# A feed-forward stage of eight token groups, written without a loop and in another order

## The edit

`token_stage`, its loop and `end_round` give way to `last_stage`, a straight program over m = 0 to 7. On TensorE the order becomes: transposes and first products of group m + 1, then second products of group m. Transposes and first products share four "side" banks in rotation. `gT` and `g2T` have two buffers each, `X` four. The narrow products of all four token tiles stand together behind the second products. Semaphores count up over the whole stage. `x` of the first group is loaded ahead of the weights, which come in two pieces; later groups are loaded as their buffers are stored. DVE works on `norm(m + 1)`, `result(m - 1)`, `squares(m + 1)` in this order, and `result` goes operation by operation over the four tiles.

```diff
-            token_stage(nc, (ps, ident, ones, ffn_w, eps), "c", x2d, out, wd=wd)
+            last_stage(nc, (ps, ident, ones, ffn_w, eps), x2d, out, wd)
...
+        gT = sb("gT", [P, 2, FC, MACRO])
+        g2T = sb("g2T", [P, 2, FC, MACRO])
...
+            load(0)
+            sp.dma_start(ffn_w[:, 0:cut], wd[:, 0:cut]).then_inc(s["ffn_w"][0], 16)
+            load(1)
+            sp.dma_start(ffn_w[:, cut:FFN_W], wd[:, cut:FFN_W]).then_inc(s["ffn_w"][1], 16)
+            for m in range(2, XB):
+                load(m)
+            for m in range(M):
+                b, tok = where(m)
+                sp.wait_ge(s["res"], (m + 1) * TT)
+                sp.dma_start(out_d[b, tok].rearrange("(t p) d -> p t d", p=P), X[:, m % XB]).then_inc(
+                    s["stored"][m % XB], 16)
+                if 1 <= m and m - 1 + XB < M:
+                    sp.wait_ge(s["stored"][(m - 1) % XB], 16 * ((m - 1) // XB + 1))
+                    load(m - 1 + XB)
...
+        def _(pe):
+            def side_bank(i):
+                if i >= 4:
+                    pe.wait_ge(s["side_out"], i - 3)
+                return ps[4 + i % 4]
+            def turn(m):
+                pe.wait_ge(s["xn"], (m + 1) * TT)
+                for c in range(DC):
+                    bank = side_bank(m * USES + c)
+                    for t in range(TT):
+                        last = nc.tensor.transpose(bank[:, t * P:(t + 1) * P], xn[:, t, c * P:(c + 1) * P], ident[:])
+                    last.then_inc(s["side"], 1)
+            def up(m):
+                pe.wait_ge(s["side_out"], m * USES + DC)
+                for h in range(FC):
+                    bank = side_bank(m * USES + DC + h)
+                    for c in range(DC):
+                        last = nc.tensor.matmul(bank[:], Wfc[:, c, h * P:(h + 1) * P], xnT[:, c, :], start=(c == 0),
+                                                stop=(c == DC - 1))
+                    last.then_inc(s["side"], 1)
+            def down(m):
+                pe.wait_ge(s["side_out"], (m + 1) * USES)
+                for t in range(TT):
+                    if m >= 1:
+                        pe.wait_ge(s["taken"], (m - 1) * TT + t + 1)
+                    for h in range(FC):
+                        nc.tensor.matmul(ps[t][:, 0:DIM + 1], gT[:, m % 2, h, t * P:(t + 1) * P], Wp[:, h, :],
+                                         start=(h == 0), stop=(h == FC - 1))
+                pe.wait_ge(s["gsum"], m + 1)
+                for t in range(TT):
+                    nc.tensor.matmul(ps[t][:, DIM + 1:DIM + 2], g2T[:, m % 2, 0, t * P:(t + 1) * P], ones[:, 0:1],
+                                     start=True, stop=True).then_inc(s["out"], 1)
+            turn(0)
+            pe.wait_ge(s["ffn_w"][0], 16)
+            up(0)
+            pe.wait_ge(s["ffn_w"][1], 16)
+            for m in range(M):
+                if m + 1 < M:
+                    turn(m + 1)
+                    up(m + 1)
+                down(m)
...
+        def _(act):
...
+            spread(0)
+            turned(0)
+            gelu(0)
+            for m in range(M):
+                if m + 1 < M:
+                    spread(m + 1)
+                    turned(m + 1)
+                if m >= 1:
+                    hidden_spread(m - 1)
+                if m + 1 < M:
+                    gelu(m + 1)
+            hidden_spread(M - 1)
...
+        def _(dve):
...
+            norm(0)
+            squares(0)
+            for m in range(M):
+                if m + 1 < M:
+                    norm(m + 1)
+                if m >= 1:
+                    result(m - 1)
+                if m + 1 < M:
+                    squares(m + 1)
+            result(M - 1)
```

More of the change, by code:

```diff
@@ L50, in pieces, with semaphores @@
     return list(zip(cuts[:-1], cuts[1:]))
-def semaphores(nc, ctx, prefix, names, keep=()):
+def semaphores(nc, ctx, prefix, names):
     made = {name: [ctx.enter_context(nc.semaphore(f"{prefix}_{name}{i}")) for i in range(count)]
             for name, count in names.items()}
[L57 to L101, removed]
+    return {name: sems if len(sems) > 1 else sems[0] for name, sems in made.items()}
 def build(nc, x, Wq, Wk, Wv, mix_rows, mem_kT, mem_v, hs_col, Wg, bg_col, Wo, WfcT, lnw_col, lnb_col, WpT,
@@ L1759, in guess_table, with last_stage, sb, where @@
     return table
+LAST_SEMS = dict(ffn_w=2, x_in=4, stat=1, std=1, xn=1, side=1, side_out=1, sq=1, gsum=1, out=1, hstat=1, hstd=1,
+                 taken=1, res=1, stored=4, link=1)
+def last_stage(nc, consts, x2d, out_d, wd):
+    ps, ident, ones, ffn_w, eps = consts
+    Wfc, Wp, Bsum, Csum = ffn_views(ffn_w)
+    USES = DC + FC
+    XB = 4
+    with ExitStack() as ctx:
+        def sb(name, shape):
+            return ctx.enter_context(nc.sbuf_tensor(f"c_{name}", shape, F32))
+        X = sb("x", [P, XB, TT, DIM])
+        xn = sb("xn", [P, TT, DIM])
+        xnT = sb("xnT", [P, DC, MACRO])
+        gT = sb("gT", [P, 2, FC, MACRO])
+        g2T = sb("g2T", [P, 2, FC, MACRO])
+        bn = sb("bn", [P, TT, 6])
+        mv = sb("mv", [P, TT, 2])
+        std = sb("std", [P, TT])
+        rstd = sb("rstd", [P, TT])
+        st = sb("st", [P, TT, 2])
+        nv = sb("nv", [P, TT])
+        nmu = sb("nmu", [P, TT])
+        hstd = sb("hstd", [P, TT])
+        hrstd = sb("hrstd", [P, TT])
+        t1 = sb("t1", [P, TT, DIM])
+        t2 = sb("t2", [P, TT, DIM])
+        s = semaphores(nc, ctx, "c", LAST_SEMS)
+        block = ctx.enter_context(nc.Block())
+        def where(m):
+            return m // U, slice(m % U * MACRO, (m % U + 1) * MACRO)
+        @block.sync
+        def _(sp):
+            def load(m):
+                b, tok = where(m)
+                sp.dma_start(X[:, m % XB], x2d[b, tok].rearrange("(t p) d -> p t d", p=P)).then_inc(
+                    s["x_in"][m % XB], 16)
+            cut = DC * HID
+            load(0)
[5 more added lines that the diff above has]
+            for m in range(M):
+                b, tok = where(m)
+                sp.wait_ge(s["res"], (m + 1) * TT)
[4 more added lines that the diff above has]
+                    load(m - 1 + XB)
+            for v in range(XB):
+                sp.wait_ge(s["stored"][v], 16 * M // XB)
+        @block.tensor
+        def _(pe):
[39 more added lines that the diff above has]
+                down(m)
+        @block.scalar
+        def _(act):
+            def spread(m):
+                act.wait_ge(s["stat"], m + 1)
+                nc.scalar.activation(std[:], mv[:, :, 1], ACT.Sqrt, bias=eps[:, 0:1]).then_inc(s["std"], 1)
+            def turned(m):
+                for c in range(DC):
+                    i = m * USES + c
+                    act.wait_ge(s["side"], i + 1)
+                    nc.scalar.activation(xnT[:, c, :], ps[4 + i % 4][:], ACT.Copy).then_inc(s["side_out"], 1)
+            def gelu(m):
+                if m >= 2:
+                    act.wait_ge(s["out"], (m - 1) * TT)
+                for h in range(FC):
+                    i = m * USES + DC + h
+                    act.wait_ge(s["side"], i + 1)
+                    if m >= 2:
+                        act.wait_ge(s["sq"], (m - 2) * FC + h + 1)
+                    nc.scalar.activation(gT[:, m % 2, h, :], ps[4 + i % 4][:], ACT.Gelu).then_inc(s["side_out"], 1)
+            def hidden_spread(m):
+                act.wait_ge(s["hstat"], m + 1)
+                nc.scalar.activation(hstd[:], nv[:], ACT.Sqrt, bias=eps[:, 0:1], scale=-1.0).then_inc(s["hstd"], 1)
+            spread(0)
[10 more added lines that the diff above has]
+            hidden_spread(M - 1)
+        @block.gpsimd
+        def _(pool):
+            for m in range(M):
+                if m >= 2:
+                    pool.wait_ge(s["out"], (m - 1) * TT)
+                for h in range(FC):
+                    pool.wait_ge(s["side_out"], m * USES + DC + h + 1)
+                    if m >= 2:
+                        pool.wait_ge(s["gsum"], m - 1)
+                    nc.gpsimd.tensor_tensor(g2T[:, m % 2, h, :], gT[:, m % 2, h, :], gT[:, m % 2, h, :],
+                                            ALU.mult).then_inc(s["sq"], 1)
+        @block.vector
+        def _(dve):
+            count = [0]
+            def link(ins):
+                count[0] += 1
+                ins.then_inc(s["link"], 1)
+                dve.wait_ge(s["link"], count[0])
+            def step(ins):
+                count[0] += 1
+                ins.then_inc(s["link"], 1)
+            def norm(m):
+                dve.wait_ge(s["x_in"][m % XB], 16 * (m // XB + 1))
+                for t in range(TT):
+                    step(nc.vector.bn_stats(bn[:, t, :], X[:, m % XB, t, :]))
+                for t in range(TT):
+                    dve.wait_ge(s["link"], count[0] - TT + 1)
+                    step(nc.vector.bn_aggr(mv[:, t, :], bn[:, t, :]))
+                dve.wait_ge(s["link"], count[0])
+                dve.sem_inc(s["stat"], 1)
+                dve.wait_ge(s["std"], m + 1)
```

(47 more changed lines are left out.)

313 lines of the change are left out of this document (removed).

## The computation

```python
def ffn(x, W_fc, ln_w, ln_b, W_proj):
    h = einsum('btd,hd->bth', x, absmean(W_fc))    # 256 -> 1024, ternary weights
    h = gelu(h)
    h = layernorm(h, ln_w, ln_b)                   # over the 1024
    return einsum('bth,dh->btd', h, absmean(W_proj))

x = x + 0.5 * ffn(layernorm(x), ...)
x = x + attention(layernorm(x), ...)
x = x + 0.5 * ffn(layernorm(x), ...)               # the last stage
```

## Baseline

| | |
|---|---|
| median of 3 runs | 4108.42 us |
| lowest and highest | 4097.76, 4109.55 us |
| the profiled execution's own time | 4095.8 us |
| its span | 4094.0 us |
| mean granted TensorE clock, as a share of full speed | 0.909 |
| PE busy | 3371.9 us (82%) |
| DVE busy | 2949.9 us (72%) |
| ACT busy | 2533.8 us (62%) |
| POOL busy | 2037.8 us (50%) |

### One profiled run, no edit

The page is one execution under the profiler, slowest core; times in us unless marked ns, Lnnn a source line. Parts: engine busy times, 40 slices in busy tenths (PEclk is TensorE's granted clock), DMA queues, the critical chain, the costliest instruction groups (busy, mean ns, idle before and its releaser), DMA issues. The chain is left out here.

```text
span 4094.0 us, 72997 instructions
## 1 busy us (share of the span) xinstructions
PE 3371.9 (82%) x22948; PEld 2144.5 (52%) x22948; DVE 2949.9 (72%) x6615; ACT 2533.8 (62%) x5828; POOL 2037.8 (50%) x5777
## 2 busy tenths in 40 slices
PE   4999999995788888888898678889888888887766
PEld 3444444442555556655556555555665555565444
DVE  3888777775578888668888857888866788873333
ACT  1344334432578889578889647788967888882111
POOL 0112112222677667577667447766767766661111
PEclk8999999997699999889999868999988999998888
DMA  2122222223456554345565235556534555511000
GB/s 102 67 93 93 82 78 88 77 82 122 124 157 172 169 168 97 97 140 165 160 169 136 53 88 152 164 165 167 122 82 133 166 168 167 136 50 40 21 20 26
DMA packets 362270, 466.34 MB, mean 114 GB/s; under 512 B 29508, under 2 KB 294084, under 8 KB 361544
## 3 DMA queue, kind: packets, MB, share of 16 engines
q1 hardware_dynamic: 361800, 461.02, 38.3%
HBM read 226.57 MB, written 234.36 MB: 113 GB/s over the span
## 5 line engine op out<-in xcount | busy, mean ns | idle before, releaser
L1384 ACT ACTIVATE junk<-D,nt 128x76 int8<-128x76 f32 (+62 forms) x1440 | 1070.8, 746 | 178.1 <-POOL nt L1469 139.8
L1296 PE MATMUL banks<-kr,E 128*128 128x128 f32 (+1 forms) x4672 | 733.2, 307 | 197.3 <-issue 97.3
L1296 PEld LDWEIGHTS banks<-kr,E 128*128 128x128 f32 (+1 forms) x4672 | 626.8, 209 | 306.9 <-issue 283.5
L1269 PE MATMUL banks<-Sg,kpre 128*128 128x109 f32 (+51 forms) x1568 | 648.1, 513 | 20.9 <-DVE D L1590 10.0
L1255 PE MATMUL banks<-kT,qT 64*128 64x343 f32 (+11 forms) x896 | 400.3, 529 | 183.4 <-DVE Sn L1579 161.7
L1407 ACT ACTIVATE AT<-banks 128x512 f32<-128x512 f32 (+3 forms) x768 | 345.8, 479 | 328.8 <-PE banks L1316 166.2
L1669 DVE SCALAR_TENSOR_TENSOR E<-D,vk,E 128x12 f32<-128x12 f32 (+56 forms) x512 | 378.7, 757 | 211.1 <-DVE vk L1625 127.2
L1605 DVE SCALAR_TENSOR_TENSOR W<-SG,sgn,W 128x76 f32<-128x76 int8 (+14 forms) x480 | 412.9, 899 | 84.3 <-POOL W L1485 82.2
L1579 DVE COPY Sn<-banks 128x686 f32<-128x686 f32 (+7 forms) x448 | 376.7, 841 | 129.2 <-PE banks L1256 119.3
L933 DVE RECIPROCAL a_ri<-a_rr 128x512 f32<-128x512 f32 x128 | 429.2, 3353 | 4.4
L1316 PE MATMUL banks<-AT,V 128*64 128x64 f32 x9216 | 366.3, 231 | 58.8 <-issue 42.1
(11 more groups left out here) (188 smaller groups left out, 5601.7 us busy)
## 6 DMA issues: line engine op xcount, KB each, us to landing
score_scratch<-Sn SPq DMA_DIRECT2D x96, 343.0 KB, 3.3
q_scratch<-a_qn SPq DMA_DIRECT2D x32, 512.0 KB, 2.8
v_scratch<-a_vo SPq DMA_DIRECT2D x32, 512.0 KB, 3.6
k_scratch<-a_qn SPq DMA_DIRECT2D x32, 512.0 KB, 2.8
gate_scratch<-a_gs SPq DMA_DIRECT2D x32, 512.0 KB, 2.7
kT<-k_scratch SPq DMA_DIRECT2D x32, 512.0 KB, 4.7
qT<-q_scratch SPq DMA_DIRECT2D x32, 512.0 KB, 6.2
gateT<-gate_scratch SPq DMA_DIRECT2D x32, 512.0 KB, 11.9
```

Of the source, the lines that this page charges most:

```text
L1269: out = nc.tensor.matmul(bank[:, 0:c], kpre[:].rearrange("p h r -> p (h r)"), Sg[:, g % 3, c0:c1], start=True, stop=not diagonal)
L1296: out = nc.tensor.matmul(ps[5 + i % 2][0:rows, c % 4 * P:(c % 4 + 1) * P], E[:, g % 4, c * P:c * P + rows], kr[:, g % 4, :], start=True, s ...
L1384: nc.scalar.activation(out, D[:, e, 1:1 + n], ACT.Sign, bias=nt[:, r, e:e + 1], scale=-1.0, accum_out=cnt[:, r, e:e + 1]).then_inc(s[f"cnt ...
```

## Expected

TensorE was taken to bound the last stage, with idle time between; 10, 20, seven times 31.5 (220.5), 15 and 12 us sum to 277.5 against 389, 111.5 less, giving 3997 us, range 3980 to 4018.

## Timing with the edit

The kernel now needs 2.8% less time.

| | before | changed |
|---|---|---|
| median of 4 runs | 4106.98 us | 3985.51 us |
| lowest to highest | 4097.76 to 4109.55 | 3984.48 to 3988.18 |
| ratio, with 95% interval | | 0.9717 (0.9698 to 0.9736) |
| profiled execution, its span | 4095.8, 4094.0 us | 3988.18, 3986.4 us |
| first DMA of the last stage at | 3705.05 us | 3711.73 us |

The last stage is 114.3 us shorter.

What follows compares the result with a forecast made beforehand.

Steps and rivals of the forecast that it cites:

- What bounds the stage and why it idled: Last stage: TensorE bounds it, busy 65.7 of 95 us a turn; meetings, x load, norm and result leave it idle.
- the four old turns: Last stage before the change: 389 us, four turns of the loop of about 95.5 us each.
- 31.5 us a group: TensorE's time per group in the changed stage: transposes, copy, first, second and narrow products; seven groups make 220.5 us.
- the transposes: TensorE's transposes in each group of the changed stage, put at 2.0 us.
- four times 3.6: TensorE's second products in each group of the changed stage, in us.
- the narrow ones: TensorE's narrow products in each group of the changed stage, put at about 0.5 us.
- TensorE should run without gaps: Changed stage: DVE needs 18 us a group, its norm covered by the second products, so TensorE runs at full clock.
- 0.7 predicted: The copy in each group, about 0.7 us against 1.2 before, as it begins after the first half.
- the predicted 10: Start of the last stage: about 10 us from its first DMA to the first transposes, 14.6 before.
- instead of 12: End of the last stage: 12 us of result and store after the last second products.
- instead of 20: Start of the last stage: 20 us for the first transposes and products at the low clock.
- The way to a slower kernel: Unbroken TensorE load gets half the clock: 61 to 62 us a group, run near 4235 us; chance of slower 0.02.

## Afterwards

### Why the prediction came out

The kernel went from 4106.98 to 3985.51 us, a ratio of 0.9717 (0.9698 to 0.9736), because TensorE, which bounds the last stage, hardly stands idle in it any more: in the profiled executions that stage went from 388.95 to 274.67 us, TensorE's idle time in it from 125.9 to 31.0 us, and its busy time, for the same 896 records, from 263.1 to 243.7 us at a higher granted clock. That is 94.9 us of idle time and 19.4 of busy time, together the 114.3 us of the stage. Predicted were 3997 us and a stage of 277.5 us.

**What bounds the stage and why it idled.** The prediction said that TensorE was busy for 65.7 of 95 us and that the meetings, the load of x, the norm and the result stood in series with it. The runs bear that out. With the order on all engines put back alone, and x still loaded ahead, the stage took 320.97 us. With the new order kept within pairs of groups, and each pair's x loaded only when the pair before was stored, it took 369.95; with both put back and only the loop and what went with it gone, 355.59. So the new order is the slower one by 14.4 us when the work stops at each pair, and the faster one by 46.3 when the next group's x is there and its norm can go ahead. Those two runs put the late load and the stop of DVE and TensorE at each pair back together; which of the two weighs more is open. Open too is whether the new order is the only way: in the trace of the old order the gaps of 6.9 us hold the end of DVE's squares and the next norm behind them, and a norm ahead of the squares was tried only for the second group of the changed kernel. Taking away the loop and its meetings, with the weights behind the first x, more buffers, and DVE's work put operation by operation over the tiles, was worth 33.4 us (388.95 - 355.59); how that divides further was read from gaps, not tried. The prediction took the four old turns as about 95.5 us each. From load to load the second and the third took 95.4 and 95.5; the first took 101.9, its x waiting beside the weights.

**31.5 us a group.** This was the prediction's sum of TensorE's work for one group, and it was 30.37. The term most too large is the transposes: the 1.98 us taken from the old trace was a time behind a gap, at the low clock. At full clock they take 1.07. The second products, with 13.9 us instead of the 14.4 of four times 3.6, were too large by half a microsecond, and the narrow ones, with 0.8, too small by 0.3.

**"TensorE should run without gaps."** This step, that every norm and result would lie under TensorE's work, missed at the two ends, and held between them. Ahead of the second group's transposes TensorE idled 6.26 us: the norm of that group stands behind the first group's Gelu and squares on DVE, and at that point there are no second products to cover it. The first products behind the gap took 16.92 us instead of 14.00. With that norm moved ahead of the squares, the gap was gone, the products took 14.00 us, and the stage 264.55 us instead of 274.67. The kernel's median was then 3980.59 us, too near 3985.51 for the intervals to tell them apart (ratio to before 0.9685 to 0.974 and 0.9698 to 0.9736). The other miss: ahead of the last group's second products TensorE waited 1.86 us for DVE to take the earlier result out of the banks, since no first products stand in between there. In the steady part only the 0.74 us of copies stays open, against 0.7 predicted.

**Start and end.** From the stage's first DMA to the first transposes it was 7.7 us instead of the predicted 10 (x landed within four microseconds when its load went ahead of the weights), and from the last matmul to the end 9.2 instead of 12. The first transposes and products took 18.15 us instead of 20. What was put too high (2.3 us ahead of the first transposes, 1.9 for those and the first products, 6.6 in six groups, 2.8 at the end) makes 13.6 us; what was put too low (6.3 and 1.9 us of gaps, 2.6 for the second group behind the first gap) makes 10.7. So the sum came within 2.8 us by luck in part: errors of both signs offset each other, and it was not right term by term.

**The way to a slower kernel.** Half the clock under an unbroken load did not come: the granted clock was 1.00 in all the windows from 3765 to 3970 us. The price that the prediction gave it, 61 to 62 us a group, was about 1 us high by its own terms, as the 2.0 us of transposes stood at the low clock already. The clock was on the change's side. With the old order and six spare matmuls in each gap, the stage took 305.84 us against 320.97 unfilled, with gaps of the same length, so the gaps cost 15.1 us more by the clock. Between the old order and the new one the clock is 11.1 of the 46.3 us, since the changed kernel still has one such gap.

The traces show two levels of that clock. In the kernel before the granted clock was 0.50 from 3811 to 3819 us, where TensorE did eight transposes behind 21.18 us of idle time, and 1.00 from 3861 to 3875 us, where it was busy throughout:

```profile
core 0: us, PE busy (x) PEld busy (x) DVE busy (x) ACT busy (x) POOL busy (x), PEclk, DMA share, GB/s
3811.00:3819.00 8.00, 1.97 (x8) 1.57 (x8) 4.00 (x13) 1.10 (x3) 0.00 (x0) 0.50 0.15 51
```

The Trainium skill, page "TensorE: Matmul & The Clock Gate", section "Part 1: The HAM clock gate", says the array's clock is halved when it has been idle and comes back with sustained work. The traces agree: the transposes take 1.97 us behind a gap of 6.87 us, 1.07 in the changed kernel's steady part without one, and 1.09 with the gap filled.

**The median against the stage.** The median fell by 121.5 us where the stage accounts for 114.3. The part ahead of it is unchanged and moves by some microseconds from run to run: before's median was 4098.89 us over 16 runs in the first set of experiments and 4097.5 over 9 in the last. Against these, 3985.51 is 113.4 and 112.0 less. So of the 11.5 us between the predicted 3997 and the measured median the stage explains 2.8, and the rest is the unchanged part.

### What to carry to other kernels

Putting the next tile's first half under this tile's second half paid here only where the next tile's input was already there: ask of each such order what loads its input, and whether a barrier or a store stands before that load. Ask also of each gap which engine's order makes it: here one norm moved on DVE closed a gap on TensorE. Read durations for the new flow from stretches in the state that it will have; a matmul time taken behind a gap is too long for a stretch without gaps. And look at the first and the last turn by themselves, for there the covering work is missing: here one norm in the wrong place cost 10 us of the stage at its start.

### What the runs showed of the hardware

Filling idle time on TensorE with useless matmuls made the stage shorter, 320.97 to 305.84 us, since the useful matmuls behind the gap ran at full clock (second products 15.39 us in the mean and 14.09; mean granted clock of the stage 0.88 and 0.97).

DVE's adds of the squares took longer where POOL squared beside them. Here is the changed kernel's timeline in a steady group:

```profile
3786.74 6.64 DVE L1575 TENSOR_TENSOR c_g2T<-c_g2T 128x512 f32<-128x512 f32 x5 [2.00 <-POOL c_g2T L1538]
...
3794.38 0.69 DVE L1575 TENSOR_TENSOR c_g2T<-c_g2T 128x512 f32<-128x512 f32 x1 [1.00 <-POOL c_g2T L1538]
```

Five adds in a row took 6.64 us, 1.33 each, and one alone 0.69; POOL's squares spread from 1.04 to 1.78 us. The Trainium skill, page "SBUF — State Buffer", section "SBUF: two separate sides", says that a DVE operation with two SBUF inputs and a GpSimd operation that reads SBUF hold a shared pair of ports in turn, each for its whole instruction. The sum of the two fits (0.69 + 1.04 = 1.73 where an add waits for a whole square, 1.33 in the mean), but no run here took the squares away from POOL. It cost TensorE nothing in the steady part, where its only waits were the 0.74 us a group for ACT's copies.
